# Last stage: three token groups in the first set and one in the second, three shared experts ahead of the tiles, down weights padded to 128 rows

### What is the reference?

```python
x = x + tanh(g_xattn[1]) * L1_xattn(layernorm(x), ctx, ctx, ...)
h = layernorm(x)
topk_idx, topk_w = gate(h, gate_w, gate_bias)      # sigmoid, 2 of 4 groups, top 4 of 16
combine_w = (one_hot(topk_idx, E) * topk_w[..., None]).sum(1)
g = einsum('th,eih->tei', h, gate_proj)
u = einsum('th,eih->tei', h, up_proj)
y = einsum('tei,ehi,te->th', silu(g) * u, down_proj, combine_w)
y = y + (silu(h @ shared_gate_w.T) * (h @ shared_up_w.T)) @ shared_down_w.T
x = x + tanh(g_ffn[1]) * y
```

### What does the change do?

The first set becomes groups 0 to 2 (63 tiles), the second group 3 alone (31 tiles); there are 94 tiles either way. Group 2 is routed in steps 22 to 37 of the last attention group, and the first set's slots follow in steps 39 to 42, a group at a time. The scatters of the first set, 32 of which began one a step at step 22, are now 48: ten of them in steps 43 to 47, the others behind the attention. Three shared experts (groups 3, 0 and 1) run ahead of the tiles and one behind them. The second half of the down product takes 128 rows instead of 64; the rows added are zeroed by GpSimd between the first set's scatters and the second's.

```diff
--- before.py
+++ after.py
@@ -77,7 +77,7 @@
 
 
 
-SETS1 = ((0, GROUPS // 2 * TILES), (GROUPS // 2 * TILES, GROUPS * TILES))
+SETS1 = ((0, (GROUPS - 1) * TILES), ((GROUPS - 1) * TILES, GROUPS * TILES))
 SETTILES1 = tuple((hi - lo) * K1 + E1 - 1 for lo, hi in SETS1)
 ROWS1 = tuple(n * P for n in SETTILES1)
 NTILES1 = sum(SETTILES1)
...
@@ -89,17 +89,17 @@
 
 
 LATE = steps_of(47, [48, 49], 50, 52, 53)
-FRONTS = {0: {0: LATE}, 1: {1: LATE}, 2: {}, 3: {2: steps_of(23, [24, 25], 28, 30, 31), 3: LATE}}
+FRONTS = {it: {it: LATE} for it in range(GROUPS)}
 PARTS1 = {1: (0, [23, 24, 26, 27, 29, 30, 32, 33, 35, 36, 38, 39, 40, 42, 43, 44]),
           2: (1, [23, 24, 26, 27, 29, 30, 32, 33, 35, 36, 38, 39, 40, 42, 43, 44]),
-          3: (2, [32, 33, 34, 35, 36, 37, 38, 39, 40, 41, 42, 43, 44, 46, 50, 51])}
-A_PLACES, A_FIRST, A_SLOTS, A_TABLE = 46, 47, 49, 51
-A_SCATTER = 22
+          3: (2, list(range(22, 38)))}
+A_PLACES, A_FIRST, A_SLOTS, A_TABLE = 38, 39, [40, 41, 42], 43
+A_SCATTER = {step: range(2 * (step - 43), 2 * (step - 42)) for step in range(43, 48)}
 SHARED_ORDER = (GROUPS - 1, 0, 1, 2)
-SHARED_AHEAD = 1
-B_PLACES_SLOT, B_FIRST_SLOT, B_SLOTS_SLOT, B_TABLE_SLOT = 14, 16, 17, 19
-B_PARTS = {i: i + 4 for i in range(12)}
-ADDS1 = {(55 + 3 * j): (j // TILES, j % TILES) for j in range(2 * TILES)}
+SHARED_AHEAD = 3
+B_PLACES_SLOT, B_FIRST_SLOT, B_SLOTS_SLOT, B_TABLE_SLOT = 18, 20, 21, 22
+B_PARTS = {i + 1: i for i in range(16)}
+ADDS1 = {(68 + 3 * j): (j // TILES, j % TILES) for j in range(8)}
 
 
 class PhaseSems:
...
@@ -775,8 +774,9 @@
                         split_values_context(it + 1)
                 if att is att1 and (it, step) in GATHER_STEPS:
                     gather(GATHER_STEPS[it, step])
-                if att is att1 and it == GROUPS - 1 and step >= A_SCATTER:
-                    scatter1(*divmod(step - A_SCATTER, TILES * K1))
+                if att is att1 and it == GROUPS - 1 and step in A_SCATTER:
+                    for n in A_SCATTER[step]:
+                        scatter1(0, n)
 
             def split_keys_context(group):
                 pool.wait_ge(s.ctx_in, FIRST + 16 * (group + 1))
...
@@ -873,7 +873,7 @@
             if n == 0:
                 if g == 0:
                     pool.wait_ge(s.cleared, 32)
-                pool.wait_ge(s.slots, set_of_group(g) + 1)
+                pool.wait_ge(s.slots, g + 1)
             pool.indirect_dma_start(
                 rows1[set_of_group(g)],
                 bass.IndirectOffsetOnAxis(ap=slot_i1[:, g * TILES * K1 + n:g * TILES * K1 + n + 1], axis=0),
@@ -893,14 +893,20 @@
             s = sems["ffn1"]
             pool.wait_ge(att1.s.scores, FIRST + GROUPS * ITEMS)
             pool.memset(hid1[:, :, I1:2 * P], 0.0).then_inc(cleared, 1)
-            for g in range(GROUPS // 2, GROUPS):
+            for g in range(GROUPS - 1):
+                for n in range(sum(len(r) for r in A_SCATTER.values()) if g == 0 else 0, TILES * K1):
+                    scatter1(g, n)
+            pool.wait_ge(cleared, 6)
+            pool.memset(wdn[64:P, :, 1, :], 0.0).then_inc(cleared, 1)
+            for n in range(TILES * K1):
+                scatter1(GROUPS - 1, n)
+            stored_to(s, SETTILES1[0])
+            for g in range(GROUPS - 1):
                 for n in range(TILES * K1):
-                    scatter1(g, n)
-            for i in range(2):
-                stored_to(s, sum(SETTILES1[0:i + 1]))
-                for g in range(i * GROUPS // 2, (i + 1) * GROUPS // 2):
-                    for n in range(TILES * K1):
-                        gather1(g, n)
+                    gather1(g, n)
+            stored_to(s, NTILES1)
+            for n in range(TILES * K1):
+                gather1(GROUPS - 1, n)
 
...
@@ -1111,18 +1117,15 @@
                 if step == LN_TURN and ahead[0] is not None:
                     pe.wait_ge(s.group_done, FIRST + it)
                     if att is att1:
-                        pe.wait_ge(f1.router_act, min(it, 2))
-                        if it == GROUPS - 1:
-                            pe.wait_ge(f1.slots, 1)
...
                 if att is att1 and ahead is not None:
-                    if step == A_PLACES and it == 2:
-                        pe.wait_ge(s.group_done, FIRST + it + 1)
-                        positions1(0, 7)
+                    if step == A_PLACES and it == GROUPS - 1:
+                        pe.wait_ge(s.proj_act, FIRST + GROUPS * att.n_act)
+                        pe.wait_ge(s.proj_dve, FIRST + GROUPS * att.n_dve)
+                        positions1(0, 6)
                     for g, at in FRONTS[it].items():
                         if step == at["turn"]:
-                            if g == 2:
-                                pe.wait_ge(f1.slots, 1)
                             ln(f1, 7, g)
...
@@ -1352,19 +1355,24 @@
                 mine = bass.ds(expert[i], 1)
                 pe.matmul(bank[4 + i % 2][:, 0:D], hT1[:, i % 2, 0, :], wdn[:, mine, 0, :].rearrange("p e d -> p (e d)"),
                           start=True, stop=False)
-                pe.matmul(bank[4 + i % 2][:, 0:D], hT1[0:64, i % 2, 1, :],
-                          wdn[0:64, mine, 1, :].rearrange("p e d -> p (e d)"), start=False, stop=True)\
+                pe.matmul(bank[4 + i % 2][:, 0:D], hT1[:, i % 2, 1, :],
+                          wdn[:, mine, 1, :].rearrange("p e d -> p (e d)"), start=False, stop=True)\
                     .then_inc(s.tile_down, 1)
 
+            pe.wait_ge(s.slots, 1)
             pe.wait_ge(s.router_act, GROUPS)
             pe.wait_ge(s.shared_in, 48)
             shared_up(0)
             turn_again(0)
             shared_down(0)
+            shared_up(1)
             turn_again(1)
+            shared_down(1)
+            shared_up(2)
             turn_again(2)
+            shared_down(2)
             pe.wait_ge(w_ffn1_in, 16 * 12)
-            pe.wait_ge(cleared, 6)
+            pe.wait_ge(cleared, 7)
             turn_tile(0)
             turn_tile(1)
             pe.wait_ge(s.table, 1)
...
-
-            lo, hi = SETS1[i]
-            shape = [P, tiles1, K1, E1]
-            of_slot = equal1[:, :].bitcast(F32).rearrange("p (t k e) -> p t k e", t=tiles1, k=K1)
+        def slots1(i, part):
+
+            lo = SETS1[i][0] + part * TILES
+            mine = within[:, part * TILES:(part + 1) * TILES, :]
             for k in range(K1):
-                ins = dve.tensor_scalar(picked_set[:, :, k, :], rank_kept[:, lo:hi, :], float(k), None, ALU.is_equal)
+                ins = dve.tensor_scalar(picked[:, :, k, :], rank_kept[:, lo:lo + TILES, :], float(k), None, ALU.is_equal)
             order.link(ins)
-            order.link(dve.tensor_tensor(of_slot, picked_set, within[:, :, :].unsqueeze(2).to_broadcast(shape), ALU.mult))
-            slot_f1 = tile_x[:, 0:tiles1 * K1]
-            order.link(dve.tensor_reduce(slot_f1.rearrange("p (t k) -> p t k", k=K1), of_slot, AX.X, ALU.add))
-            dve.tensor_copy(slot_i1[:, lo * K1:hi * K1], slot_f1).then_inc(f1.slots, 1)
+            order.link(dve.tensor_tensor(of_share, picked, mine.unsqueeze(2).to_broadcast([P, TILES, K1, E1]), ALU.mult))
+            slot_f1 = tile_x[:, 0:TILES * K1]
+            order.link(dve.tensor_reduce(slot_f1.rearrange("p (t k) -> p t k", k=K1), of_share, AX.X, ALU.add))
...
@@ -2248,10 +2259,12 @@
             apply_again(0)
             gated(0)
             apply_again(1)
-            for part in range(4):
-                route_part(GROUPS - 1, part)
+            add_shared(0)
+            gated(1)
             apply_again(2)
-            add_shared(0)
+            add_shared(1)
+            gated(2)
+            add_shared(2)
             gated_tile(0)
             for i in range(NTILES1):
                 if i in B_PARTS:
@@ -2259,7 +2272,7 @@
                 if i == B_FIRST_SLOT:
                     first_rows1(1, 6)
                 if i == B_SLOTS_SLOT:
-                    slots1(1)
+                    slots1(1, 0)
                 if i == B_TABLE_SLOT:
                     table1(1)
                 if i in ADDS1:
@@ -2267,15 +2280,10 @@
                 turned_hidden(i)
                 if i + 1 < NTILES1:
                     gated_tile(i + 1)
-            for o in range(SHARED_AHEAD, GROUPS):
-                if o == GROUPS - 1:
-                    add_tile(2, 0)
-                    add_tile(2, 1)
-                gated(o)
-                if o == GROUPS - 1:
-                    add_tile(2, 2)
-                    add_tile(2, 3)
-                add_shared(o)
+            gated(3)
+            for t in range(TILES):
+                add_tile(2, t)
+            add_shared(3)
             for t in range(TILES):
                 add_tile(GROUPS - 1, t)
 
```

More of the change, by code:

```diff
@@ L316, in build @@
     rows1 = [nc.dram_tensor(f"rows{i}_1", [n, D], F32).ap() for i, n in enumerate(ROWS1)]
-    within = sb("within", [P, GROUPS // 2 * TILES, E1])
     rank_kept = sb("rank_kept", [P, GROUPS * TILES, E1], BF16)
```

(68 more changed lines are left out.)

### What did one profiled run look like?

How to read it: one execution, slowest core, us unless ns; L and a number is a source line. 1 busy time by engine, 2 the same in 40 slices (tenths; PEclk the granted TensorE clock), 3 DMA queues, 4 the chain that set the end, 5 groups by cost and what they waited for, 6 DMA issues and landing times.

```text
span 1037.6 us, 20471 instructions
## 1 busy us (share of the span) xinstructions
PE 854.4 (82%) x5914; PEld 618.8 (60%) x5914; DVE 664.1 (64%) x2445; ACT 568.9 (55%) x1790; POOL 543.1 (52%) x665
## 2 busy tenths in 40 slices
PE   4779798977879497998898899699767799999980
PEld 1446465555768386975676576467545566666640
DVE  2688887888755036458848877795874663355343
ACT  4889796974444143477657566565631344444420
POOL 3778685865705812037845564542685027273064
PEclk9699898998899799999999799899988899999996
DMA  7500008000122221100000000500041124343222
GB/s 260 159 1 12 1 18 255 2 1 2 29 87 80 60 56 45 52 17 21 15 7 14 9 12 14 112 2 1 15 117 52 36 81 123 93 126 99 67 72 56
DMA packets 85947, 59.10 MB, mean 57 GB/s; under 512 B 14417, under 2 KB 80849, under 8 KB 85457
## 3 DMA queue, kind: packets, MB, share of 16 engines
q1 hardware_dynamic: 79696, 45.20, 15.3%
q0 software_dynamic: 6144, 12.60, 4.1%
HBM read 32.07 MB, written 25.69 MB: 56 GB/s over the span
## 4 chain that ended last, share of the span: by engine, by line
PE 56%; DVE 21%; issue 8%; POOL 7%; DMA 4%; ACT 3%; SPq 2%; POOLq 0%; DVEq 0%; ACTq 0%
PE bank L1070 6%; PE bank L1056 5%; PE bank L1337 5%; DVE p L1892 5%; PE bank L1151 4%; PE bank L1231 3%; PE bank L1355 3%; POOL gathered L887 3%; PE bank L1009 3%; PE bank L1087 2%; PE bank L1095 2%; DMA x_tile<-rows 2%; PE bank L924 2%; POOL p L759 2%; PE bank L1325 2%
## 5 line engine op out<-in xcount | busy, mean ns | idle before, releaser
L759 POOL TENSOR_TENSOR p<-p,rden 128x512 f32<-128x512 f32 (+2 forms) x384 | 255.6, 695 | 143.9 <-DVE rden L1884 142.8
L1470 ACT ACTIVATE p<-p,nmax 128x256 f32<-128x256 f32 (+1 forms) x512 | 240.8, 477 | 71.0 <-DVE nmax L1892 70.6
L1892 DVE CUSTOM_DVE_ANT_0 p<-bank,mask 128x256 f32<-128x256 f32 (+1 forms) x512 | 175.5, 381 | 54.4 <-PE bank L1056 53.2
L1070 PE MATMUL bank<-ident,p 128*128 128x128 f32 x896 | 152.3, 301 | 20.6 <-POOL p L759 11.9
L1070 PEld LDWEIGHTS bank<-ident,p 128*128 128x128 f32 x896 | 110.4, 152 | 55.9 <-issue 33.7
L887 POOL DMA_INDIRECT gathered<-rows,slot_i x64 | 61.0, 953 | 78.9 <-DMA rows<-y_tile 60.0
L1470 ACT ACTIVATION_READ_ACCUMULATOR p<-p,nmax 128x1 f32 x512 | 99.3, 194 | 0.0
L1480 ACT ACTIVATE pt<-bank 128x384 f32<-128x384 f32 (+1 forms) x136 | 69.3, 509 | 44.8 <-PE bank L1070 44.2
L2245 DVE COPY hT<-bank 128x256 f32<-128x256 f32 x94 | 39.9, 424 | 83.0 <-PE bank L1345 78.4
L1903 DVE COPY pt<-bank 128x512 f32<-128x512 f32 (+1 forms) x120 | 78.1, 651 | 9.2 <-PE bank L1070 8.9
L1056 PE MATMUL bank<-k,q 64*128 64x128 f32 (+1 forms) x512 | 62.2, 363 | 20.1 <-DVE nmax L1892 20.1
(11 more groups left out here) (287 smaller groups left out, 1925.6 us busy)
## 6 DMA issues: line engine op xcount, KB each, us to landing
rows<-zeros SPq DMA_DIRECT2D x2, 3008.0 KB, 18.3
x_tile<-rows SPq DMA_DIRECT2D x94, 64.0 KB, 2.0
rows<-y_tile SPq DMA_DIRECT2D x94, 64.0 KB
w<-in_w SPq DMA_DIRECT2D x2, 2304.0 KB, 13.4
x_tile<-rows_in SPq DMA_DIRECT2D x46, 64.0 KB, 1.9
rows_in<-y_tile SPq DMA_DIRECT2D x46, 64.0 KB
ctxT<-in_ctxT SPq DMA_DIRECT2D x8, 256.0 KB, 3.3
rows_in<-zeros SPq DMA_DIRECT2D x1, 1984.0 KB, 12.0
```

Of the source, the lines that this page charges most:

```text
L759: ins = pool.tensor_tensor(pn, pn, inv, ALU.mult)
L1070: ins = pe.transpose(out[:, col:col + P], att.p[:, n % att.pbuf, lo + kt * P:lo + (kt + 1) * P], ident[:, :])
L1470: act.activation(pn, pn, ACT.Exp, bias=nmax[:, n % ITEMS, qt:qt + 1], scale=-1.0, accum_out=den[:, n % ITEMS, qt:qt + 1]).then_inc(s.exped, 1)
L1892: ins = dve.tensor_tensor_reduce(att.p[:, n % att.pbuf, lo:lo + wd], src[:, lo:lo + wd], mask, -1.0, -2 * NEG, ALU.add, ALU.min, accum_out ...
```

### How fast was the old version?

| what | value |
|---|---|
| time, median of three runs | 1041.12 us |
| profiled execution, its time and span | 1039.37 us, 1037.6 us |
| busy over the span | PE 854.4, DVE 664.1, ACT 568.9, POOL 543.1 us |
| 738.00 to 776.00 us (end of the attention) | PE 25.57, DVE 27.55, POOL 33.04 us busy, granted clock 0.82 |
| 776.00 to 811.20 us (up to the first tile) | PE 22.99, POOL 15.66 us busy, clock 0.79 |
| 811.20 to 984.00 us (94 tiles, 1.84 us each) | PE 167.27, DVE 86.49 us busy, clock 0.98 |
| 984.00 to 1037.60 us (behind the tiles) | PE 26.11, POOL 30.50 us busy, clock 0.82 |
| scatters (L877): first start, issue to landing | 738.2 us, 2.2 us |
| transpose of a tile of x (L1325), of the hidden rows (L1345), mean | 325 ns, 274 ns |

### Did it help?

New time over old: 1.0064, so slower.

The changed kernel takes 1049.09 us against 1041.46 us for the kernel before (medians of 19 runs each): ratio 1.0064, 95% interval 1.0042 to 1.0086, so 0.6% slower. The profiled executions have spans of 1046.9 and 1037.6 us, 9.3 us apart.

The account below looks back on a forecast made before the run. It took GpSimd's scatters to bound the start, TensorE the tile loop and GpSimd's gathers the end: 841+110 = 951, plus 4, 80 and 9 gives 1044 us span against 1037.6. Timed forecast 1046 us, range 1034 to 1058.

Parts of the forecast that it names:

- The path it named: Whole last stage: GpSimd's scatters delay the first tile, 63 tiles follow, then GpSimd's 64 gathers set the end, 1044 us span.
- The late start: Start of the tile loop: the first tile comes near 841 us instead of 811.2, +30 us, behind the scatters.
- Freeing the attention steps of scatters: Final attention steps: without scatters between GpSimd's normalizations they take about 4 us less, first slots at about 771 us.
- Group 3's normalization step: Between the first set's scatters: group 3's rstd near 783 us, eight of 48 scatters ahead of it, 40 after.
- Two more shared experts in front: Before the tile loop: at an estimated 11 us each they fit in the wait for the first tile and cost nothing.
- Padding: Tile loop: 128 rows in the second down product save up to 0.14 us a tile; 0.10 taken, 1.84 to 1.74.
- The end by GpSimd: After 63 tiles, at 951 us: 4 us for stores, 64 gathers without pause in 80 us, then 9 us, ending at 1044.
- the loop's end: End of all 94 tiles: near 1004 us, ahead of the 48th gather, so the gathers need not pause.
- The feared low clock: Start of the tile loop: an idle TensorE before it may start it at a low granted clock; no size given.

### Why the prediction came out right

The prediction was 1046 us for the measured 1049.1: little change, leaning to slower. The path it named was the measured one. Its range was 24 us wide for an effect of 7.6 us, several of its terms were off by 1 to 3 us and partly cancelled, and its time for the end of the tile loop missed; that it came within 3 us is in part luck.

**The main cause.** The tiles cannot start before the first set is scattered, and a set of three groups needs 48 scatters on GpSimd, all behind the routing of the third group. Before, the first set had 32 scatters, from 738.2 us on: 14 of them between the normalizations of the attention and 18 behind, the last at 795.8 us. TensorE, busy with routing and a shared expert, came to the first tile only at 808.4 us, as the kernel before shows:

```profile
795.80 0.96 POOL L877 DMA_INDIRECT rows<-xn,slot_i  x1 [0.30 <-issue]
...
808.40 0.42 PE L1325 MATMUL bank<-ident,x_tile 128*128 128x128 f32 x1
```

Now the first scatter starts at 774.1 us and the last at 835.2, 39.4 us later than before; 8.4 us of that are room that TensorE's own work had left, and the first transpose of a tile comes at 839.4 us, 31.0 us later. With 12 of these scatters left out the kernel took 1030.4 us, 1.2% less than the change as a ratio to the kernel before, and its first transpose came 14.4 us earlier, counted from its first scatter.

From that transpose to the end the change gives back 21.7 us (229.2 before, 207.5 after). The path before went through 94 tiles (179.8 us to the first gather behind them, at 988.2 us) and 32 gathers; now it goes through 63 tiles and all 64 gathers. With the new grouping and the padding taken out, the 63 tiles took 123.5 us, 56.3 less, and the 32 further gathers 40.2 more, which leaves 16.1 us for the regrouping. The other 5.6 us are the padding (213.1 against 207.5). The sum, 31.0 - 16.1 - 5.6 = 9.3 us, is the difference of the spans.

**The late start** was forecast as +30 us, with a scatter each 1.26 us; measured are +30.9 for the first tile's product (842.06 against 811.20) and 1.26. Two terms inside it missed. Freeing the attention steps of scatters was taken to give 4 us and gave 5.6: the output product began at 770.3 instead of 775.9 us. Yet the first scatter, estimated at 771, came at 774.1, because GpSimd waited 8.1 us for the slots, which VectorE finished only at 773.3; it was busy 33.8 of 38 us in 738 to 776 instead of 27.6, since the third group's routing had moved there. So none of the ten scatters that were placed in the last attention steps ran between normalizations. In the timelines, the first line of the kernel before, the others of the kernel after:

```profile
775.88 7.41 PE L1151 MATMUL bank<-wo,ctx 128*128 128x128 f32 x64
```

```profile
770.33 7.41 PE L1154 MATMUL bank<-wo,ctx 128*128 128x128 f32 x64
774.09 1.08 POOL L877 DMA_INDIRECT rows<-xn,slot_i  x1 [8.11 <-DVE slot_i L1828]
```

Group 3's normalization step between the scatters (its rstd) was forecast at 783 and came at 784.3: 12 us had been left for the eight scatters ahead of it, which need 10.1, and that made up for most of the 3 us.

**Two more shared experts in front cost nothing**, as forecast, at 9.0 us each instead of the 11 estimated. TensorE was done near 820 us and idle for 19.7 us; with one expert in front, and three behind the loop, the first transpose stood at 839.2 against 839.4. What the forecast did not have is that behind the loop they would have cost: that kernel's span was 5.1 us longer, because TensorE's last expert kept VectorE from the last 16 adds until 1043 us (timed, its ratio of 1.0108, interval 1.0025 to 1.0191, holds the changed kernel's 1.0064).

**Padding** was forecast at 0.10 us a tile, from the excess of the 64-row product and of the transpose behind it. Taking it out of the changed kernel made 63 tiles 5.5 us longer, 0.087 each; put alone into the kernel before, it shortened 94 tiles by 8.8 us, 0.094 each (timed, that kernel was at 0.9964, interval 0.9927 to 1.0001). In the timelines of TensorE the second half of the down product starts 0.23 us behind the first instead of 0.31, and the transpose 0.22 to 0.29 behind it instead of 0.42, while the next step comes 0.69 behind the up product (with `wexp`) instead of 0.59:

```profile
932.93 0.48 PE L1355 MATMUL bank<-wdn,hT 64*128 x2
933.35 0.33 PE L1325 MATMUL bank<-ident,x_tile 128*128 128x128 f32 x1
```

are of the kernel before, and of the kernel after:

```profile
931.48 0.39 PE L1358 MATMUL bank<-wdn,hT 128*128 x2
931.77 0.30 PE L1328 MATMUL bank<-ident,x_tile 128*128 128x128 f32 x1
932.00 0.85 PE L1340 MATMUL bank<-wexp,xT 128*128 x2
932.69 0.38 PE L1348 MATMUL bank<-ident,hid 128*128 128x128 f32 x2
```

The Trainium skill, "TensorEngine Tiling (Array Packing)", Key Properties, says that changing the tiling mode drains TensorE. The Trainium skill, "TensorEngine Tiling (Array Packing)", Available Configurations, lists tiles of 64 rows and of 128 rows as different configurations. The extra time on both sides of the 64-row product, and its going away with 128 rows, agree with that; no run here sees the drain itself. Why the up product became longer is open.

**The end by GpSimd** held, but with less room than was said. Sixty-four gathers ran without a pause and the end followed. The first gather, forecast at 955 us, came at 957.4, and from there to the end took 89.5 us for the 89 forecast (the forecast's 9 us stand behind the last gather's own 1.25, the 10.4 in the traces before and after count from its start); together that is the 2.9 us between the forecast span of 1044 and 1046.9.

The step that missed is the loop's end, forecast near 1004 us: its last store was issued at 1011.8, so only about 4 us lay between it (with its landing) and group 3's first gather at 1017.6. Some 2 of the 8 us were there by the first gather. Part of the rest is a wait that the forecast lacked: VectorE's first add, placed by tile number, waits 3.0 us for its gather, and TensorE then runs 6 us at a clock of 0.50. With 12 gathers left out that wait was 1.0 us, the clock stayed at 1.00 and the loop was 4.9 us shorter; no run separates the wait and the clock from the smaller number of gathers and adds. That kernel took 1039.0 us, about 7 us less than the changed kernel by their ratios and not the 15 us of those gathers, and GpSimd then waited 7.5 us for the last tile's store.

The feared low clock at the loop's start was no difference: the granted clock was 0.50 in the first 5 us of the loop in both kernels (811.2 to 816.0 before, 840 to 845 after), and both ran at 1.00 about 10 us later.

### What carries over to other kernels?

Splitting work into a large first and a small second part shortens what is left at the end by the second part's issues, but the first part can't start until all its inputs are routed and issued: price both ends in the same unit, here 1.26 us of GpSimd for each indirect DMA. Before, 14 of 32 scatters shared the attention's steps, which ended 5.6 us earlier without them, and the others ran while TensorE had work of its own up to the first tile, with 8.4 us to spare. Gathered behind the slots of three groups, all 48 stood on the path at 1.26 us each, and the start lost more than the end saved. Work placed in a stage overlaps with it only if its input is ready there: the ten scatters placed in the last steps waited for their slots. And a bundle of parts should be timed part by part: the padding here was worth 5.6 us of span and was hidden under a regrouping that, without it, made the span 16.2 us longer (1053.8 against 1037.6).

### What did the runs show of the hardware?

An indirect DMA of 128 rows of 512 B, gather or scatter, occupied GpSimd for 0.94 to 0.96 us in the median (single ones up to 1.2, in the kernel before up to 1.4) and, where one followed another, was followed by 0.30 us of issue, throughout the last stage of the kernel after, with the DMA engines at shares from 0.15 to 0.48. That its pace is the same with TensorE and the tile loads running beside it was relied on, and held.

In the tile loop, a float32 product over 64 rows took longer than one over 128 (322 to 324 against 275 to 281 ns a record), and so did the 128-row transpose behind it (325 to 332 against 299 to 303).

A pause of about 3 us of TensorE, within a loop at full clock, was followed by 6 us at half clock (966 to 972 us, 0.50): by these rows the pause cost the loop more than its own length.
